# A fused attention and expert kernel: causal mask of the row maxima added by TensorE, maxima of several heads in one VectorE instruction, max rows sent SBUF to SBUF, projections two batches ahead

## The edit

The mask is added in PSUM by a second matmul (the bf16 identity times a 128 x 128 bf16 mask, over the diagonal tile), so that VectorE reduces without a mask, one instruction for 1, 2 or 4 heads of equal width: 7 in place of 16 per quad. One of the three PSUM tiles of the A scores' ring pairs with another into a tile of 1024 columns, used in turn with the third. The A scores no longer read the rows from 72 on, so the load of zeros into them is gone. The max rows go from `negm` straight into `Q`, in two transfers. The projections, rope and splits of batch b+2 are made in batch b (those of 1 and 2 in batch 0). The duties beside the units are moved to the new positions; the parts of the diff that only renumber them are cut.

```diff
-    KROWS = 96
+    BROWS = MROW + 2
...
-    AUNITS = [(h, tiles) for h in range(4) for tiles in ([(0, 0), (1, P)], [(2, 0)], [(3, 0)])]
+    AUNITS = [(3, (0, 1)), (0, (0, 1, 2, 3)), (3, (2, 3)), (2, (0,)), (1, (0, 1, 2, 3)), (2, (1,)), (2, (2, 3))]
     NA = len(AUNITS)
-    A_BESIDE = [2, 1, 1, 1, 1, 2, 1, 1, 1, 1]
+    A_AT = [0, 1, 2, 4, 5, 7, 8]
...
+        a_pair = ctx.enter_context(nc.psum_tensor("a_pair", [P, 1024], F32))
+        a_lone = ctx.enter_context(nc.psum_tensor("a_lone", [P, 512], F32))
...
+        def a_unit(a):
+            qt, heads = AUNITS[a]
+            n = P * (qt + 1)
+            base = a_pair if a % 2 == 0 else a_lone
+            step = n if n != 384 else 512
+            return qt, heads, n, base, step
...
-        negm = sb("negm", [16, 2, P], BF16)
+        negm = sb("negm", [16, 2, 2, P], BF16)
...
+        def prepared(b, j):
+            if j == 0 and isinstance(b, int) and b == 0:
+                return 1
+            if j == 1 and isinstance(b, int) and b == 0:
+                return 2
+            if j == 0 and not (isinstance(b, int) and b + 2 > B - 1):
+                return b + 2
+            return None
...
-                sp.dma_start(Q[MROW:MROW + 2, j].rearrange("p h n -> p (h n)").bitcast(F32), zeros_in).then_inc(slot_loaded[j], 16)
...
+            v.tensor_copy(maskb[:], amask[:]).then_inc(s["masks_cast"], 1)
+            dve.wait_ge(s["ident_loaded"], 16)
+            v.tensor_copy(identb[:], ident[:]).then_inc(s["masks_cast"], 1)
...
             def rowmax(b, j, a):
-                for qt, c in tiles:
-                    n = P * (qt + 1)
-                    v.tensor_tensor_reduce(bank[:, c:c + n], bank[:, c:c + n], amask[:, S - n:S], 1.0, -BIG, ALU.add, ALU.max,
-                                           rmax[:, j % 2, 4 * h + qt:4 * h + qt + 1]).then_inc(s["rowmax_done"], 1)
+                v.tensor_reduce(rmax[:, j % 2, :].rearrange("p (h t) -> p h t", t=TS)[:, heads[0]:heads[-1] + 1, qt],
+                                base[:, 0:len(heads) * step].rearrange("p (h n) -> p h n", n=step)[:, :, 0:n],
+                                AXX, ALU.max).then_inc(s["rowmax_done"], 1)
...
             def scores_a(b, j, a):
-                for qt, c in tiles:
-                    ins = t.matmul(bank_a[a % 3][:, c:c + P * (qt + 1)], Q[0:KROWS, j, h, qt * P:(qt + 1) * P],
-                                   K[0:KROWS, j, h, 0:P * (qt + 1)], start=True, stop=True)
+                for i, h in enumerate(heads):
+                    t.matmul(base[:, i * step:i * step + n], Q[0:MROW, j, h, qt * P:(qt + 1) * P],
+                             K[0:MROW, j, h, 0:n], start=True, stop=False)
+                    ins = t.matmul(base[:, i * step + n - P:i * step + n], identb[:], maskb[:], start=False, stop=True)
                 ins.then_inc(s["a_ready"], 1)
...
-            def store_max(b, j):
-                act.wait_ge(s["negm_ready"], 2 * g + 2)
-                act.dma_start(m_dram[bass.ds(g * 16, 16), :], negm[:].rearrange("p k q -> p (k q)")).then_inc(s["m_stored"], 16)
             def load_max(b, j):
-                act.wait_ge(s["m_stored"], 16 * g + 16)
-                act.wait_ge(s["rowmax_done"], 16 * (g + 1))
-                act.dma_start(Q[MROW:MROW + 2, j].rearrange("p h (t q) -> p (h t) q", q=P),
-                              m_dram[bass.ds(g * 16, 16), :].rearrange("a (k q) -> k a q", k=2)).then_inc(m_loaded[j], 16)
+                act.wait_ge(s["negm_ready"], 2 * g + 2)
+                for k in range(2):
+                    act.dma_start(Q[MROW + k:MROW + k + 1, j].rearrange("p h (t q) -> p (h t) q", q=P),
+                                  negm[:, j % 2, k, :]).then_inc(m_loaded[j], 16)
...
-                        if u in (3, 6):
-                            step = store_max if u == 3 else load_max
+                        if u == 3:
...
-                        if j == 0 and not last and u in (0, 3, 6, 8):
+                        if prep is not None and u in (0, 3, 6, 8):
                             i = (0, 3, 6, 8).index(u)
-                            project(b + 1, i // 2, i % 2)
+                            project(prep, i // 2, i % 2)
```

More of the change, by code:

```diff
@@ L117, in sem @@
             return ctx.enter_context(nc.semaphore(name))
[L119 to L124, removed]
+        a_pair = ctx.enter_context(nc.psum_tensor("a_pair", [P, 1024], F32))
+        a_lone = ctx.enter_context(nc.psum_tensor("a_lone", [P, 512], F32))
+        banks = [ctx.enter_context(nc.psum_tensor(f"bank{i}", [P, 512], F32)) for i in range(5)]
+        bank_a = [a_pair[:, 0:512], a_pair[:, 512:1024], a_lone[:, 0:512]]
+        bank_b = banks[0:2]
+        bank_o = banks[2]
+        bank_proj = banks[3]
+        bank_misc = banks[4]
+        def a_unit(a):
[4 more added lines that the diff above has]
+            return qt, heads, n, base, step
         ident = sb("ident", [P, P])
@@ L129, in build @@
         sinT = sb("sinT", [P, S])
-        amask = sb("amask", [P, S])
+        amask = sb("amask", [P, P])
+        maskb = sb("maskb", [P, P], BF16)
+        identb = sb("identb", [P, P], BF16)
         tri = sb("tri", [P, P])
@@ L229, in sequences @@
                 body(b, b >= EXPERT_FROM)
-            with eng.Fori(EXPERT_FROM + 1, B - 1) as b:
+            with eng.Fori(EXPERT_FROM + 1, B - 2) as b:
                 body(b, True)
+            body(B - 2, True)
             body(B - 1, False)
+        def prepared(b, j):
[6 more added lines that the diff above has]
+            return None
         def is_last(b):
@@ L354, in body @@
                     load_expert(e, 0)
-                if not last:
-                    store_parts(b + 1, 0)
+                prep = prepared(b, 0)
+                if prep is not None:
+                    store_parts(prep, 0)
                 if begun(b):
                     store_o(b - 1, 3)
-                if not last:
-                    store_parts(b + 1, 1)
-                if begun(b):
                     finish_gather(b - 1)
+                else:
+                    store_parts(prep, 1)
                 if not last:
                     next_slot(b, 0)
+                if begun(b) and prep is not None:
+                    store_parts(prep, 1)
+                if not begun(b):
+                    store_parts(prepared(b, 1), 0)
                 if experts:
@@ L378, in body @@
                     next_slot(b, 1)
+                if not begun(b):
+                    store_parts(prepared(b, 1), 1)
                 if begun(b):
@@ L391, in body @@
                     store_o(b, 2)
-            sp.wait_ge(s["rows_set"], 4)
+            sp.wait_ge(s["rows_set"], 2)
             store_parts(0, 0)
@@ L517, in rowmax @@
             def rowmax(b, j, a):
-                h, tiles = AUNITS[a]
                 g = QUADS * b + j
-                bank = bank_a[a % 3]
+                qt, heads, n, base, step = a_unit(a)
                 if a == 0:
@@ L648, in body @@
                 for j in range(QUADS):
+                    prep = prepared(b, j)
+                    prep_before = prepared(b, j - 1) if j > 0 else None
                     for a in range(NA):
@@ L653, in body @@
                             rowmax(b + 1, j - 2, a)
-                        if a == 2 and j < 3:
+                        if a == 1 and j < 3:
                             neg_max(b, j + 1)
-                        elif a == 2 and not last:
+                        elif a == 1 and not last:
                             neg_max(b + 1, 0)
[L658 to L667, removed]
+                        if prep_before is not None and a in (0, 2):
+                            split(prep_before, 1, 1 + a // 2)
+                        if prep is not None:
+                            if a in (0, 2, 4, 5):
+                                i = (0, 2, 4, 5).index(a)
+                                ropes(prep, i // 2, i % 2)
+                            if a in (3, 4, 5):
+                                split(prep, 0, a - 3)
+                            if a == 6:
+                                split(prep, 1, 0)
                         if last:
@@ L670, in body @@
                                 add_ffn(FFN_AT.index((j, a)))
-                            if j > 1 and a == 2:
+                            if j > 1 and a == 1:
                                 scale_o(j - 2)
@@ L675, in body @@
                                 route_weights()
-                            if (j, a) == (0, 5):
+                            if (j, a) == (0, 3):
                                 route_places()
-                            if j == 1 and a in (1, 5):
-                                route_slots(a // 4)
+                            if j == 1 and a in (1, 3):
+                                route_slots(a // 2)
                         if begun(b):
@@ L682, in body @@
                                 finish_recip(b - 1)
-                            if (j, a) == (3, 7):
```

(54 more changed lines are left out.)

27 lines of the change are left out of this document (12 added, 15 removed).

## The program it belongs to

```python
q, k = rope(split_heads(xn @ Wq)), rope(split_heads(xn @ Wk))   # 16 heads of 8 channels
scores = einsum('bhqd,bhkd->bhqk', q, k) / 8 ** 0.5
scores = where(tril, scores, -inf)                              # causal
attn = softmax(scores, axis=-1)
att = einsum('bhqk,bhkd->bhqd', attn, v) -> (B, S, 128) @ Wo
logits = relu(xn @ rw1 + rb1) @ rw2 + rb2                       # top 2 of 8 experts, softmax of the two
h = relu(disp @ ew1[e] + eb1[e]); eo = h @ ew2[e] + eb2[e]      # 512 places per expert
out = x + att + weighted_sum_of_two_experts(eo)
```

## Where the time went without the edit

| what | value |
|---|---|
| time, median of 3 runs (range) | 557.05 us (555.95 to 558.05) |
| the profiled execution: its span (its time as the profiler has it; no other time of that execution is recorded) | 551.7 us |
| TensorE (PE) busy | 452.9 us, 82% |
| VectorE (DVE) busy | 400.0 us, 73% |
| ScalarE (ACT) busy | 273.7 us, 50% |
| GpSimd (POOL) busy | 276.5 us, 50% |
| L527, the masked maxima on DVE, x512 | 239.6 us busy, 88.8 us idle before them, 85.0 of it ended by PE bank L1028 |
| L527, the reads of the accumulator that go with them, x512 | 71.3 us busy |
| L1028, the A scores on PE, x512 | 132.3 us busy, 25.5 us idle before, 15.9 of it ended by DVE rmax L527 |
| L1048, the B scores on PE, x512 | 128.9 us busy, 15.2 us idle before, 10.0 of it ended by DMA Q<-m_dram |
| L794, the mask of the probabilities on POOL, x320 | 129.8 us busy |
| chain of work that ended last, by engine | PE 34%, DVE 20%, DMA 14%, issue 12%, POOL 12%, ACT 4% |

### One profiled run, no edit

How to read it: one execution, slowest core, us unless ns; L and a number is a source line. 1 busy time by engine, 2 the same in 40 slices (tenths; PEclk the granted TensorE clock), 3 DMA queues, 4 the chain that set the end, 5 groups by cost and what they waited for, 6 DMA issues and landing times.

```text
span 551.7 us, 11095 instructions
## 1 busy us (share of the span) xinstructions
PE 452.9 (82%) x2873; PEld 214.2 (39%) x2873; DVE 400.0 (73%) x1515; ACT 273.7 (50%) x487; POOL 276.5 (50%) x473
## 2 busy tenths in 40 slices
PE   3877967868795898789889798987889878987984
PEld 1333423423232343234355344553356433552433
DVE  3887759899875879588856796676856777665843
ACT  2443630346544556465646365453646446453680
POOL 4723200136888789786326632365325643365460
PEclk9988996689988888799999999998989999997997
DMA  5398500054428455635765648246673468454274
GB/s 167 94 272 279 141 2 2 1 194 109 127 85 248 112 140 196 182 110 147 240 188 101 143 147 245 66 99 163 213 192 56 115 160 266 115 101 101 87 206 121
DMA packets 87008, 79.07 MB, mean 143 GB/s; under 512 B 10960, under 2 KB 74500, under 8 KB 86856
## 3 DMA queue, kind: packets, MB, share of 16 engines
q1 hardware_dynamic: 77040, 74.33, 46.2%
q0 software_dynamic: 6656, 3.38, 5.2%
q10 hardware_dynamic: 3272, 0.90, 0.8%
HBM read 39.78 MB, written 43.65 MB: 151 GB/s over the span
## 4 chain that ended last, share of the span: by engine, by line
PE 34%; DVE 20%; DMA 14%; issue 12%; POOL 12%; ACT 4%; SPq 2%; DVEq 0%; ACTq 0%; POOLq 0%
DVE bank L527 7%; PE bank L1060 6%; POOL probs L794 5%; PE bank L1048 5%; PE bank L1028 4%; POOL slot_rows L766 4%; PE bank L1010 4%; PE bank L1107 4%; PE bank L985 3%; PE bank L1100 3%; DMA Q<-in_zeros_dram 3%; DMA Q<-m_dram 3%; DMA rope<-ffn_rows 3%; ACT probs L904 2%; DMA qk_dram<-parts 2%
## 5 line engine op out<-in xcount | busy, mean ns | idle before, releaser
L527 DVE CUSTOM_DVE_ANT_0 bank<-bank,amask 128x128 f32<-128x128 f32 (+3 forms) x512 | 239.6, 514 | 88.8 <-PE bank L1028 85.0
L904 ACT ACTIVATE probs<-bank 128x512 f32<-128x512 f32 x320 | 185.3, 599 | 204.2 <-PE bank L1048 195.5
L794 POOL TENSOR_SCALAR_AFFINE_SELECT probs<-probs 128x256 f32<-128x256 f32 (+1 forms) x320 | 129.8, 494 | 198.1 <-ACT probs L904 196.3
L1028 PE MATMUL bank<-K,Q 96*128 96x128 bf16 (+3 forms) x512 | 132.3, 320 | 25.5 <-DVE rmax L527 15.9
L1048 PE MATMUL bank<-Q,K 96*128 96x512 bf16 (+3 forms) x512 | 128.9, 316 | 15.2 <-DMA Q<-m_dram 10.0
L1060 PE MATMUL bank<-probs,vaug 128*32 128x512 f32 (+3 forms) x1024 | 101.1, 470 | 25.2 <-POOL probs L794 25.2
L1048 PEld LDWEIGHTS bank<-Q,K 96*128 96x128 bf16 x512 | 46.9, 101 | 113.3 <-issue 55.8
L1028 PEld LDWEIGHTS bank<-K,Q 96*128 96x128 bf16 x512 | 47.8, 102 | 72.7 <-DVE rmax L527 34.0
L766 POOL DMA_INDIRECT slot_rows<-xrow,slot x64 | 65.1, 1017 | 12.7 <-issue 12.7
L527 DVE DVE_READ_ACCUMULATOR2_ANT rmax<- 128x1 f32 x512 | 71.3, 139 | 0.0
L782 POOL DMA_INDIRECT ffn_rows<-eo,back x32 | 49.9, 1559 | 12.7 <-issue 9.1
(11 more groups left out here) (112 smaller groups left out, 423.2 us busy)
## 6 DMA issues: line engine op xcount, KB each, us to landing
qk_dram<-parts SPq DMA_DIRECT2D x48, 384.0 KB
Q<-qk_dram SPq DMA_DIRECT2D x32, 288.0 KB
K<-qk_dram SPq DMA_DIRECT2D x32, 288.0 KB
o_dram<-osb SPq DMA_DIRECT2D x28, 256.0 KB
ffn_rows<-zrow SPq DMA_DIRECT2D x9, 256.0 KB, 3.9
slot_rows<-zrow SPq DMA_DIRECT2D x8, 264.0 KB, 5.5
dsp<-slot_rows SPq DMA_DIRECT2D x8, 264.0 KB, 4.8
res<-in_L_attn_x_dram SPq DMA_DIRECT2D x8, 256.0 KB, 2.9
```

Source lines behind the costliest of these rows:

```text
L527: v.tensor_tensor_reduce(bank[:, c:c + n], bank[:, c:c + n], amask[:, S - n:S], 1.0, -BIG, ALU.add, ALU.max, rmax[:, j % 2, 4 * h + qt:4 * ...
L794: p.affine_select(out=tile, in_=tile, compare_op=ALU.is_ge, fill=0.0, base=0, pattern=pattern, channel_multiplier=-1).then_inc(s["probs_ma ...
L904: a.activation(probs[:, j % 2, u * 512:(u + 1) * 512], bank_b[u % 2][:], ACT.Exp, scale=SCALE).then_inc(s["exp_done"], 1)
L1028: ins = t.matmul(bank_a[a % 3][:, c:c + P * (qt + 1)], Q[0:KROWS, j, h, qt * P:(qt + 1) * P], K[0:KROWS, j, h, 0:P * (qt + 1)], start=True ...
```

## Forecast, written ahead of the run

The prediction took TensorE and VectorE to share the bound where the change acts. Gains of 6 us before the loop, 12 in routing batches and 8 in expert quads made about 26 us less: 532 us, range 508 to 560.

## Measured

New time over old: 1.0245, so slower.

The changed kernel took 568.23 us (median of 4 runs, 566.9 to 572.69), against 556.5 us for the kernel before (4 runs, 550.93 to 558.05). The ratio is 1.0245, with a 95% interval of 1.0175 to 1.0314.

What follows compares the result with a forecast made beforehand.

Steps and rivals of the forecast that it cites:

- VectorE's saving: Maxima of the A scores: 311 us on VectorE, 9.7 per quad, become an estimated 6.5; 3.2 less per quad, some 100 in all.
- The gains of 6, 12 and 8 us: Time saved: 6 us before the loop, 12 in the routing batches' 12 quads, 8 in the experts' 16; about 26 us less.
- The waits for VectorE: TensorE between 110 and 510 us: loses 6.9 us of waits before A scores and part of weight loads' 22.6 us.
- The mask matmuls: Sixteen added 128-column matmuls per quad on TensorE: at least 59 ns each, 30 us in all, with unhidden weight changes perhaps 50.
- The way to the other side: Mask matmuls over 100 ns each unhidden: 51 us on TensorE against some 35 of waits removed, about 573 us; slower 0.16.
- The DMA waits: TensorE between 110 and 510 us: waits for max rows from DRAM, 8.9 us, and for the zeros, 8.8, are removed.
- The start: Before the loop, two quads of maxima run with nothing beside them: 2 x 3.2 = 6 us less.
- Routing and expert batches: Twelve routing quads, VectorE-bound in part, gain 1 us each, 12; sixteen expert quads lose perhaps 1 us of waits each, net 8.

## Review

### Why the prediction was wrong

532 us was forecast, 508 to 560, and 568.23 was measured. The main cause of the outcome is that the change put the work on TensorE's in-order path and kept that path waiting. TensorE's busy time rose by 34.3 us, while its idle time fell by only 15.1 us, and VectorE's busy time fell by 42 us where 100 were forecast. The slowdown comes in two halves, each shown by a run. The sixteen mask matmuls per quad, added alone to the kernel before, cost 6.5 us (561.72 against 555.21; the interval allows 1.8 to 7.6). The new ring of one pair and one lone PSUM tile, with its seven coarse places, costs about 7 us more: with the old ring of three banks put back and all else of the change kept, the kernel took 561.49 us in place of 568.23. The rest of the change sums to nothing that the runs can tell: in the old ring 561.49 us with all of it, 561.72 with the mask matmuls alone. The two numbers add up to about the measured rise of 12 us, but only in this order: taken out of the finished kernel, the mask matmuls gave nothing (568.19 us).

**VectorE's saving (wrong, the step that failed first).** The prediction added 239.6 us of masked maxima and 71.3 us of accumulator reads to 311 us, 9.7 per quad, set seven reductions of 6.5 us in all against them, and so took 3.2 us per quad, 100 in all, off VectorE. The 6.5 was right: 205 us over 32 quads are 6.4 each. The 9.7 was not, because each read runs beside the next maximum; from start to start the sixteen maxima of a quad take 7.2 us when they follow each other directly. VectorE's busy time fell from 400.0 to 358.0 us, 1.3 per quad. The gains of 6, 12 and 8 us were drawn from this saving and from the waits. Even what was saved was worth nothing by itself: in the old ring, grouping the maxima on top of the mask matmuls took 29 us off VectorE and cut TensorE's waits for the maxima from 44.8 to 33.4 us, and the time stayed (562.0 against 561.7 us).

**The waits for VectorE (wrong).** The prediction took waits to shrink as VectorE's busy time shrinks. They grew a little. Two of the three banks became one tile, filled by up to eight matmuls and read by one instruction of 1.2 us, and TensorE comes back for it two units later. So weight loads and matmuls of the A scores stood before the maxima for 41.7 + 18.7 us over the run, where they had stood 41.6 + 15.9 with VectorE 42 us busier (400.0 against 358.0 in all). With the old ring of three banks put back the waits fell to 20.2 + 7.1 us, although VectorE was busier than in the changed kernel (369.8 us), and 6.7 us of time came back. With the reductions cut to 128 columns per head and nothing else changed the waits fell to 10.3 + 1.6 us and the time to 553.16 us. That 15 us hung on the reductions' length is shown. It is more than the ring gave back, and the short reductions also took 101 us off VectorE, reading 2048 columns per quad in place of 5120; how the 15 us divide between shorter holds and a freer VectorE wasn't tried.

**The mask matmuls (right in size).** The forecast of 30 us in all, perhaps 50, was 34.3 us of busy time, or 67 ns each if all of the rise is theirs. The Trainium skill's page "TensorE: Matmul & The Clock Gate", section "Back-to-back issue gap", gives about 81 ns per matmul for a stream of weight load and 128-column matmul; this trace is under that for short rows of such pairs, which start 59 ns apart at 2.4 GHz (eight from 368.09 to 368.50 us in the changed kernel):

```profile
368.09 0.22 PE L1028 MATMUL a_lone<-K,Q 72*128 72x128 bf16 x1
368.15 0.22 PE L1030 MATMUL a_lone<-maskb,identb 128*128 128x128 bf16 x1
368.20 0.22 PE L1028 MATMUL a_lone<-K,Q 72*128 72x128 bf16 x1
368.26 0.22 PE L1030 MATMUL a_lone<-maskb,identb 128*128 128x128 bf16 x1
```

The prediction let nearly all of it reach the end; of 29 us added to the kernel before, 6.5 did. The way to the other side that the prediction named, over 100 ns each and 573 us, had nearly the right time for a reason that the runs don't bear out.

**The DMA waits (right by themselves, worth nothing).** The wait for the max rows fell from 8.9 to 1.6 us as forecast. With the rows sent SBUF to SBUF alone the kernel took 552.58 us against 555.21, a ratio of 0.9979 whose interval (0.9937 to 1.0021) holds 1; TensorE waited 2.3 us longer for GpSimd's mask and 2.8 for the zeros. In the changed kernel the zeros' 8.8 us went, and the load of K held the same matmuls for 7.7 us. A wait in the table is where the order stood last, and its sum isn't a gain.

**The start (right number, wrong cause).** The forecast of 6 us from two quads of maxima before the loop looks kept: the first exponential came 5.3 us earlier. But the first reduction already began 6.3 us earlier, at 71.0 us and not 77.3, and from there to the first exponential it took 21.7 us, against 20.7. VectorE was busy 2.3 us less in that stretch (17.9 and 15.6 us) where 6.4 had been forecast, and the stretch got no shorter; the granted clock was the same, 0.65 and 0.66. The lead comes with work taken out of the part before. Two fills of Q on GpSimd, 3.5 us each, are gone from it: the kernels that keep them began their reductions at 75.2 to 77.3 us, those without at 70.6 to 71.1. These kernels differ in more than the fills, so which piece gave the lead isn't shown.

**Routing and expert batches (wrong sign).** Forecast were 12 us less in the twelve routing quads and 8 less in the expert quads; measured were 9.7 more and 9.2 more, and the last batch, for which nothing was forecast, took 4.8 more. The stages of each kernel (us, one profile each; the first column is the time to the first exponential):

| kernel | start | batch 0 | batches 1, 2 | batches 3 to 6 | batch 7 |
|---|---|---|---|---|---|
| before | 98.0 | 49.4 | 103.0 | 248.3 | 38.3 |
| changed | 92.7 | 58.6 | 103.5 | 257.5 | 43.1 |
| changed, no mask matmuls | 92.0 | 56.9 | 113.9 | 249.4 | 41.9 |
| changed, short reductions | 89.7 | 58.6 | 103.1 | 247.6 | 41.0 |
| changed, old ring | 91.0 | 58.8 | 106.9 | 248.0 | 41.2 |
| before, with mask matmuls | 97.8 | 52.0 | 102.3 | 257.6 | 38.2 |
| the same, maxima grouped | 97.1 | 49.2 | 104.6 | 256.6 | 38.0 |

In the expert batches taking out the mask matmuls, shortening the reductions or undoing the ring each gives back 8 to 10 us of the changed kernel, and the mask matmuls alone cost the kernel before as much. Batch 0 loses 9.2 us, and none of these edits gives them back. It now prepares two batches, which the prediction didn't price. In the old ring the kernel that prepares two takes 58.8 us there, at a granted clock of 0.84, and the one that prepares one 49.2, at 0.97; it is the expert batches that gain 9 us from it (248.0 against 256.6), though these two kernels differ in the rows and the zeros as well. But with the new ring and one batch ahead (588.4 us in all), batch 0 still took 55.7 us, so that two batches are the whole cause there isn't shown.

**The clock.** The first reading of the result, that the mask matmuls are to blame, was put to the test by taking them out, and the time stayed at 568.19 us. TensorE was granted 0.856 to 0.862 of its clock in place of 0.912 to 0.924, which makes some 157 us of the profiled span at 1.2 GHz in place of 100 (twice what the mean lacks to 1, times the span). Most of the addition lies in batches 1 and 2, where TensorE ran 569 matmuls in place of 699 and the clock fell from 0.90 to 0.76: they took 10.4 us longer, about what the other stages gained. The Trainium skill's page "TensorE: Matmul & The Clock Gate", section "The HAM clock gate", says that the throttled state is the default and that activity releases it; the traces agree in both directions, since adding the same matmuls to the kernel before raised the clock from 0.905 to 0.928 to 0.931 to 0.951. The count of matmuls isn't all: with just as many, the old ring with grouped maxima was granted 0.929 to 0.948 with projections one batch ahead and 0.903 to 0.917 with two. So in these kernels matmuls removed or added were worth less than their columns.

What stays open: whether the mask matmuls would be worth removing from the finished kernel at an equal clock, what batch 0 loses to each part, and why relieving VectorE gave nothing in the old ring when shortening the reductions gave 15 us in the new one; the relief was 29 us in the one and 101 in the other. The stage times rest on one profile for each kernel.

### What to carry to other kernels

Before a saving is taken from instruction times, look whether they overlap: their sum was 311 us here, and the whole engine gave back 42. When a reduction moves off one engine by adding matmuls to the busiest in-order engine, price what one buffer is held for (fill, wait and read), not the other engine's total: larger groups make fewer instructions and longer holds. Don't book a wait from the table as a gain until one run with that wait alone removed has moved the time; here the wait for the max rows went without it, and so did 11 us of waits for the maxima with 29 us of VectorE's work. And before blaming added matmuls, take them out and read the granted clock beside the time.

### What the runs showed that I had not expected

- Taking 512 matmuls of 128 columns out of the changed kernel lowered the granted clock from about 0.915 to 0.858 in every run and left the time where it was (568.23 and 568.19 us); adding as many to the kernel before raised it to 0.931 to 0.951.
- One reduction over a pair of PSUM banks, 1024 columns, took 1218 ns, and one over 384 columns 555 ns: 1.04 ns per column and some 157 ns fixed, the same slope as the masked maximum before. The masked maximum's 139 ns read of the accumulator ran beside the next instruction, so dropping it gave less than its length.
- The two transfers of 4 KB SBUF to SBUF landed in 2.2 us in the middle, but their issue held ScalarE's queue for 1.15 us in all, and ScalarE stood 14.5 us in all before exponentials waiting for "issue" (0.3 us in the kernel before, 8.1 with these transfers alone put into it):

```profile
195.78 1.15 ACTq L882 DMA_DIRECT2D Q<-negm  x2
```

```profile
ACT probs L909 <- issue: 14.5, 22, 1.4
```
